# Reciprocal square roots in a one-core decoder layer: eight VectorE operations in place of ten

## The diff under test

The helper keeps its first guess from the bit pattern. Of its three Newton rounds of three operations each, the first two give way to one third-order round of four operations, and one Newton round stays. The result of the third-order round is larger than the root by a constant factor, and the constants of the Newton round take it out. The instruction count of one loop goes from 13 to 11, and that of the other from 101 to 91, for the counters of the semaphore waits.

```diff
+CUBIC = 1.5 ** 0.5
...
                 t = nt1[:, 0:n]
                 own(dve.tensor_scalar(y.bitcast(I32), a.bitcast(I32), -0.5, RSQRT_GUESS, ALU.mult, ALU.add))
-                for i in range(3):
-                    own(dve.tensor_tensor(out=t, in0=y, in1=y, op=ALU.mult))
-                    own(dve.scalar_tensor_tensor(out=t, in0=t, scalar=-0.5, in1=a, op0=ALU.mult, op1=ALU.mult))
-                    own(dve.scalar_tensor_tensor(out=y, in0=t, scalar=1.5, in1=y, op0=ALU.add, op1=ALU.mult))
+                own(dve.tensor_tensor(out=t, in0=y, in1=y, op=ALU.mult))
+                own(dve.scalar_tensor_tensor(out=t, in0=t, scalar=CUBIC, in1=a, op0=ALU.mult, op1=ALU.mult))
+                own(dve.scalar_tensor_tensor(out=t, in0=t, scalar=-10.0 / 3.0 * CUBIC, in1=t,
+                                             op0=ALU.add, op1=ALU.mult))
+                own(dve.scalar_tensor_tensor(out=y, in0=t, scalar=7.5, in1=y, op0=ALU.add, op1=ALU.mult))
+                own(dve.tensor_tensor(out=t, in0=y, in1=y, op=ALU.mult))
+                own(dve.scalar_tensor_tensor(out=t, in0=t, scalar=-0.5 / 64, in1=a, op0=ALU.mult, op1=ALU.mult))
+                own(dve.scalar_tensor_tensor(out=y, in0=t, scalar=1.5 / 4, in1=y, op0=ALU.add, op1=ALU.mult))
...
-            PROJ_STEPS = 13
+            PROJ_STEPS = 11
...
-            MIX_STEPS = 101
+            MIX_STEPS = 91
```

## What the kernel has to compute

```python
def l2norm(x):
    return x * jax.lax.rsqrt(jnp.sum(x * x, -1, keepdims=True) + 1e-06)
def head_stats(x):
    ...
    l2 = jnp.sqrt((x * x).sum(-1))
    return jnp.stack([mean, var, am, l2], -1).mean(2)
def rmsnorm(x, w):
    return x * jax.lax.rsqrt((x * x).mean(-1, keepdims=True) + EPS) * w
def _layernorm(x, axis=-1, eps=1e-05):
    m = jnp.mean(x, axis=axis, keepdims=True)
    v = jnp.var(x, axis=axis, keepdims=True)
    return (x - m) / jnp.sqrt(v + eps)
...
x = _layernorm(x + _L0_attn_ref(x, ...))
x = _layernorm(x + _L0_xattn_ref(x, ctx_1024, ctx_1024, ...))
x = _layernorm(x + _L0_ffn_ref(x, ...))
```

## Baseline

| what | value |
|---|---|
| median of 3 runs | 472.37 us (471.81 to 473.17) |
| time of the profiled execution | 472.83 us |
| its span on the core | 471.1 us |
| mean granted TensorE clock | 0.841 of full |
| TensorE matmul busy | 350.7 us (74%) |
| VectorE busy | 317.4 us (67%), 1049 instructions |
| ScalarE busy | 152.0 us (32%) |
| chain that ended last, by engine | VectorE 40%, TensorE 38%, issue 12%, DMA 4%, ScalarE 4% |

### One profiled run, no edit

One profiled execution on the slowest core, in us unless ns is written; L12 is line 12 of the kernel. 1 busy time (PEld: TensorE's weight loads), 2 busy tenths in 40 slices (PEclk: granted clock), 3 DMA queues, 4 the chain that ended last, 5 costly groups with the idle time before them and its releaser, 6 DMA issues.

```text
span 471.1 us, 8238 instructions
## 1 busy us (share of the span) xinstructions
PE 350.7 (74%) x2912; PEld 239.2 (51%) x2912; DVE 317.4 (67%) x1049; ACT 152.0 (32%) x267; POOL 37.4 (8%) x74
## 2 busy tenths in 40 slices
PE   3978985968952468343374998979989799878992
PEld 2544553768940456111243556565566555655672
DVE  3046567768999825966536957668876788777535
ACT  1232332223354335222030442224422343314240
POOL 6000000007940000000000000000000000000000
PEclk9999998579966556655567899998999989998997
DMA  7670110299625500000010000000200000000000
GB/s 215 193 196 25 22 22 0 53 287 245 179 69 115 111 4 5 0 1 0 0 46 1 22 1 0 24 0 1 68 1 22 0 0 22 0 1 1 24 1 22
DMA packets 51601, 23.54 MB, mean 50 GB/s; under 512 B 18248, under 2 KB 51056, under 8 KB 51312
## 3 DMA queue, kind: packets, MB, share of 16 engines
q1 hardware_dynamic: 35056, 14.71, 12.5%
q10 hardware_dynamic: 16512, 8.39, 7.0%
HBM read 18.77 MB, written 3.28 MB: 47 GB/s over the span
## 4 chain that ended last, share of the span: by engine, by line
DVE 40%; PE 38%; issue 12%; DMA 4%; ACT 4%; DVEq 1%; SPq 0%; ACTq 0%; POOL 0%
PE bank L484 6%; PE bank L706 5%; PE bank L714 5%; DVE prod L1458 4%; DVE inv L1460 4%; PE bank L459 3%; DVE as_t L1438 3%; DVE nt L1162 3%; DVE nt L1163 3%; PE bank L478 2%; DVE as_t L1260 2%; PE bank L511 2%; DVE as_t L1251 2%; DMA early<-blocks 2%; DVE sm L1164 2%
## 5 line engine op out<-in xcount | busy, mean ns | idle before, releaser
L714 PEld LDWEIGHTS bank<-w_sb,as_t 128*128 128x128 f32 x512 | 61.1, 194 | 22.9 <-issue 18.8
L1018 ACT ACTIVATE as_t<-bank,cb 128x512 f32<-128x512 f32 x64 | 43.3, 686 | 76.1 <-PE bank L706 60.8
L714 PE MATMUL bank<-w_sb,as_t 128*128 128x128 f32 x512 | 63.9, 280 | 5.0 <-ACT as_t L1018 5.0
L706 PE MATMUL bank<-as_t,w_sb 128*128 128x512 f32 x128 | 66.6, 648 | 0.0
L1438 DVE SCALAR_TENSOR_TENSOR as_t<-bank,as_t 128x128 f32<-128x128 f32 x128 | 36.0, 344 | 23.4 <-PE bank L714 21.1
L459 PE MATMUL bank<-ident,as_t 128*128 128x128 f32 (+1 forms) x64 | 12.1, 319 | 33.9 <-DVE as_t L1260 15.7
L484 PE MATMUL bank<-wtap,xc_pad 128*128 128x384 f32 x96 | 35.5, 509 | 0.0
L706 PEld LDWEIGHTS bank<-as_t,w_sb 128*128 128x128 f32 x128 | 24.1, 207 | 20.2 <-issue 18.8
L1229 DVE TENSOR_TENSOR as_t<-bank,masks 128x512 f32 (+1 forms) x32 | 20.0, 686 | 17.2 <-PE bank L511 17.2
L459 PE MATMUL bank<-ident,early 128*128 128x128 f32 x96 | 17.2, 309 | 17.7 <-DVE early L1208 6.0
L459 PEld LDWEIGHTS bank<-ident,as_t 128*128 128x128 f32 (+1 forms) x64 | 7.4, 145 | 42.1 <-DVE as_t L1260 17.3
(11 more groups left out here) (217 smaller groups left out, 614.1 us busy)
## 6 DMA issues: line engine op xcount, KB each, us to landing
toep<-taps_back ACTq DMA_DIRECT2D x8, 1024.0 KB, 8.6
toep<-x SPq DMA_DIRECT2D x8, 256.0 KB, 2.7
early<-x SPq DMA_DIRECT2D x4, 256.0 KB, 3.6
w_sb<-w SPq DMA_DIRECT2D x1, 1024.0 KB
w_sb<-w SPq DMA_DIRECT2D x2, 512.0 KB
blocks<-as_t SPq DMA_DIRECT2D x16, 64.0 KB, 2.0
early<-blocks SPq DMA_DIRECT2D x1, 1024.0 KB, 8.0
src<-vb SPq DMA_DIRECT2D x16, 64.0 KB, 6.5
```

The lines of the kernel that those rows point to most:

```text
L706: pe.matmul(ps[4 + half][:, :], w1_sb[:, e, half * 128:half * 128 + 128], x2_c.rearrange("p b t -> p (b t)"), start=True, stop=True).then_ ...
L714: last = pe.matmul(bank(6 + e % 2)[:, b, :], hid[:, e % 2, half, b * L:(b + 1) * L], w2_sb[:, e, half, :], start=(half == 0), stop=(half = ...
L1018: act.activation(hid[:, e % 2, half, :], ps[4 + half][:, :], ACT.Relu, bias=c_of("b1", 2 * e + half)).then_inc(s["hid_ready"], 1)
```

## On the chip

The edit saved 1.1% of the run time.

The changed kernel took 466.79 us (median of 4 runs, 465.66 to 467.77) where the kernel before took 472.09 us in the runs taken with it. The ratio is 0.9892, with a 95% interval of 0.9864 to 0.9919: 5.3 us less, of the 8.0 us that were forecast. In the later comparisons a few executions ran 1 to 2% longer at a lower granted clock; the medians given there hold them, the ratios and their intervals leave them out.

What follows compares the result with a forecast made beforehand. The prediction took the helper's serial VectorE operations to lie mostly on the chain of waits: 472.4 - 9.1 for the operations on it + 1.1 given back to TensorE = 464.4 us, range 461.5 to 469.0.

Steps and rivals of the forecast that it cites:

- priced an operation at 0.2 us: Helper's serial string on VectorE: each operation costs about 0.2 us, mostly fixed, whatever its constants and nearly whatever its size.
- the estimate was 11.6 us: VectorE time saved in the helper: two operations out of each of 29 calls, 58 x 0.2 = 11.6 us.
- 78% of this to be on the path: Of the helper's VectorE string, 78% lies on the chain of waits, which leaves about 9.1 us of gain.
- 1.1 us for TensorE: Last stage: TensorE's queue of expert matmuls now and then ends last, giving back 1.1 us of the gain.
- the two terms: The helper's 78% share on the chain, leaving 9.1 us, and the 1.1 us given back to TensorE's matmuls.
- the clock as the way to a slower time: Last stage: one 40 us stretch at 0.75 clock adds 11 us, ending near 475 us; slower by over 0.3%: 0.05.

## Afterwards

### Why the forecast direction was right and a third of the gain was missing

The main cause of the measured 5.3 us is what the change says: 58 dependent VectorE operations less at about 0.2 us each, most of them on the path. What kept it from more is a stall of instruction fetch: with the last loop of VectorE's stream (over the groups, two turns) moved back by 32 empty instructions and nothing else changed, the kernel took 463.80 us instead of 466.45 us in the same round of runs, 8.9 us under the kernel before. Below, the lead is how much earlier the same VectorE instruction starts in the changed kernel's trace than in that of the kernel before.

- The prediction priced an operation at 0.2 us, whatever its constants and almost whatever its size. That was right on 4 and 16 columns; on 64 it is 0.26 us. The lead grows by about 0.4 us across nearly every call of the helper, 12.0 us in all 29; the estimate was 11.6 us.
- It took 78% of this to be on the path, by the helper's share of the chain of waits, and then took off 1.1 us for TensorE, a figure without a working. Together that gives back 3.6 us. In the trace the waits of VectorE away from the stall gave back about 2.8 us, some 0.26 us of it at each of three waits in the chunk recurrence, where the prediction expected it: the calls bring 12.0 us, the stall and the half clock behind it take 5.3 us, two falls of the clock that only the kernel before has bring 2.7 us, and 6.6 us are left at the end. So the size was about right, and the two terms can't be told apart.
- That the kernel without the stall gains 8.8 and 8.9 us in two rounds of runs, so near the 8.0 us forecast, is in part luck. The prediction's sum had no term for stretches of half clock of TensorE elsewhere; in the first trace of that kernel the two falls it is spared bring 2.7 us, and one of its own costs about 4.2 us.
- The step that failed is the silent one that an operation taken out only takes time out. It also shortens the code, and 30 instructions less ahead of the last loop put the loop's beginning where its branch back has to fetch it again. The changed kernel then issues nothing on VectorE for 3.13 us (3.43 us idle there; 0.54 us before), and 18 packets of code are fetched instead of 13. The lead falls from 8.21 to 5.32 us.
- This gap in VectorE's work is followed by a second loss. TensorE stands idle for 2.53 us, its granted clock falls from 1.00 to 0.53 for the next 7 us, and the lead falls on to 2.90 us. In all four traces of kernels whose loop begins at the earlier place the gap is there, and the clock is 0.51 to 0.53 for 7 to 10.5 us behind it. Of the four traces without a gap one, with the new form in the loop and behind it alone, has a fall at this place too, for 3.8 us, so an idle stretch of this length is not the only way to it. The prediction named the clock as the way to a slower time, as something that the moved work might do; what it did here is follow an idle stretch that the fetch had made.
- The two halves do not add up. With the eight-operation form ahead of the loop alone, which shifts the loop, the kernel took 474.29 us against 472.88 us before: it has the gap, and 10.5 us of half clock behind it, and the lead falls from 6.8 to 0.5 us. With the form in the loop and behind it alone, which leaves the loop's beginning in place, it took 467.97 us and has no gap.

The Trainium skill, "Runtime: NRT & Kernel Launch", section "Instruction fetch mechanics", says that a taken branch whose target lies outside the window of code at hand forces a DMA fetch before execution goes on. The trace agrees: 3.13 us without an instruction behind the branch, and five packets more. The page has the code come in blocks of 16 KiB; the packets of the queue that changes here are of about 8 KB (0.11 MB in 13), so for this queue the measured size is the one to go by. How much code the engine holds, and at which instruction the loop crosses, was not tried; shown is that the earlier place stalls and one 30 or 32 instructions later does not.

### What to carry to other kernels

Count an instruction taken out twice: once as its time, and once as a shift of all the code behind it, and after any change of length look at the gap behind each loop's branch (idle time that the profile puts down to "issue") and at the packets of the instruction queues. Where a loop stalls, a few empty instructions in an idle place ahead of it can win it back, here 2.65 us for 32 of them. To find where a gain went, set the same instruction of the two traces side by side and follow how far the one runs ahead of the other: here that showed about 0.4 us won at nearly every call and 2.9 us lost at one branch. The shares of two chains of waits can't be subtracted: the helper's share went out of sight while its calls still took their time.

### What was not expected of the hardware

A program with more instructions was faster, and a shorter one fetched more code: 18 packets against 13. The gap at the loop's branch is alike in the four traces that have it, 3.06 to 3.43 us of idle time.

TensorE's clock gives and takes as much as the change does. In the kernel before, a fall of the clock around 305 us (0.55 and 0.59 in the two stretches of 2 us from 304 to 308 us) cost 1.6 us that the changed kernel did not pay: two groups of matmuls took 1.96 and 2.78 us there, and 1.07 and 2.05 us in the changed kernel, where the clock stayed at 1.00. A second one, 0.57 from 430 to 434 us, cost another 1.1 us, which the lead holds in its rise from 2.90 to 6.24 us. The changed kernel with its last loop moved back by 32 empty instructions has a fall that neither the kernel before nor the changed kernel has, in both of its traces. Windows of the first:

```profile
380.00:388.00 8.00, 6.52 (x25) 3.04 (x25) 6.97 (x28) 2.54 (x4) 0.00 (x0) 1.00 0.11 33
388.00:398.00 10.00, 10.00 (x42) 8.73 (x41) 7.01 (x25) 1.95 (x4) 0.00 (x0) 0.52 0.00 0
398.00:406.00 8.00, 7.17 (x44) 5.17 (x44) 3.68 (x19) 2.73 (x5) 0.00 (x0) 0.96 0.00 0
```

Ahead of it TensorE is busy for 6.52 of 8 us, while in the changed kernel's stretch with the same matmuls it is busy for 7.33 of 8 us and the clock stays at 1.00. Over this stretch the kernel with the moved loop, which had been 6.2 us ahead of the changed kernel, falls back to 2.0 us ahead, so without it that kernel might have been some 4 us faster still; that is an estimate from these two traces, and what would keep the clock up there was not tried.
